# Mask rows of a decoder layer: loaded first, filled by two engines in smaller steps

### What is the reference?

```python
x = _layernorm(x + _L0_attn_ref(x, ...))    # scores masked where j < i
x = _layernorm(x + _L0_xattn_ref(x, ctx))   # scores masked where |i - j| > 64
x = _layernorm(x + _L0_ffn_ref(x, ...))     # top 2 of 8 experts, silu(u) * v
```

### What does the change do?

The table `marks` gets a load and a semaphore of its own, right behind xT and the qkv weights. DVE fills the mask rows of q and k in four copies, one for each ring slot (a pair of batches): the first pair's two early, the second pair's between the first batches' maxima. ACT fills those of x1 (four steps, one ring slot each) and ctx (four, half a ring slot each). TensorE waits for the fills of the slot that it reads. One wait of `gate_tanh` is dropped. All turn numbers of all plans change, the load order too.

```diff
 SYNC_PLAN = {
-    ("load_ctxT",): (0, 17, 178, ...),
-    ("load_xT",): (1, 15, 56, ...),
-    ("load_qkv_weights",): (2,),
-    ("load_constants", 0): (4,),
+    ("load_xT",): (0, 7, 47, ...),
+    ("load_qkv_weights",): (1,),
+    ("load_marks",): (2,),
+    ("load_ctxT",): (3, 54, 134, ...),
+    ("load_constants", 3): (8,),
+    ("load_constants", 0): (24,),
...
 SCALAR_PLAN = {
-    ("qk_middle",): (27, 37, 62, 79, ...),
+    ("qk_middle",): (21, 31, 57, 82, ...),
+    ("cross_marks", 0): (25,),
+    ("cross_marks", 1): (33,),
+    ("cross_marks", 2): (36,),
+    ("cross_marks", 3): (44,),
+    ("cross_marks", 4): (52,),
+    ("cross_marks", 5): (75,),
+    ("cross_marks", 6): (85,),
+    ("cross_marks", 7): (116,),
-    ("exponential", 0, 0): (126, 175, 224, ...),
+    ("exponential", 0, 0): (132, 166, 228, ...),
...
 VECTOR_PLAN = {
-    ("qk_rest", 0): (23, 32, 60, 72, ...),
-    ("set_marks", 0): (26,),
-    ("set_marks", 1): (35,),
-    ("set_marks", 2): (44,),
-    ("set_marks", 3): (49,),
-    ("split_expert_weights", 0): (54,),
-    ("maximum", 0, 0): (69, 99, ...),
+    ("set_marks", 0): (12,),
+    ("qk_rest", 0): (16, 26, 53, 73, ...),
+    ("set_marks", 1): (19,),
+    ("split_expert_weights", 0): (38,),
+    ("maximum", 0, 0): (64, 87, ...),
+    ("set_marks", 2): (102,),
+    ("set_marks", 3): (120,),
...
-    CONSTANTS = (4, 3, 4, 3)
+    CONSTANTS = (3, 3, 4, 3)
...
+                elif step == "load_marks":
+                    sp.dma_start(marks[TERMS * HD:], mask_rows.rearrange("i s r n -> r (i s) n")[:, :, 0:P])\
+                        .then_inc(marks_in, 16)
...
-                    if k == 0:
-                        pe.wait_ge(marks_set, 2 * i + 2)
+                    if i == 0 and k in (0, 2):
+                        pe.wait_ge(marks_set, k + 2)
+                    if i == 1 and k < 4:
+                        pe.wait_ge(cross_marks_set, (3, 4, 7, 8)[k])
...
+                elif step == "cross_marks":
+                    n, = which
+                    name, m, half = (("x1", 0, 0), ("ctx", 0, 0), ("ctx", 0, 1), ("x1", 1, 0),
+                                     ("x1", 2, 0), ("ctx", 1, 0), ("ctx", 1, 1), ("x1", 3, 0))[n]
+                    if n == 0:
+                        act.wait_ge(marks_in, 16)
+                    if name == "x1":
+                        rows = slice(TERMS * HD, KS)
+                        dst, row = stack["x1"][rows, m], marks[rows, 2, None, :]
+                    else:
+                        rows = slice(TERMS * HD, KS + 2)
+                        dst = stack["ctx"][rows, m, 8 * half:8 * half + 8].rearrange("r h (b n) -> r (h b) n", n=P)
+                        row = marks[rows, 3, None, :]
+                    act.copy(dst, row.broadcast_to(dst.shape)).then_inc(cross_marks_set, 1)
...
                     act.wait_ge(gate_step, GATE_STEPS * k + 3)
-                    wait(act, gate_step, GATE_STEPS * k - 1)
...
-                name, rows = (("q", MR), ("k", MR + 2), ("x1", MR), ("ctx", MR + 2))[n]
+                name, rows = (("q", MR), ("k", MR + 2))[n % 2]
                 rows = slice(TERMS * HD, TERMS * HD + rows)
                 if n == 0:
-                    dve.wait_ge(consts_in[0], 16 * CONSTANTS[0])
-                dst = stack[name][rows].rearrange("r g h n -> r (g h n)").rearrange("r (x n) -> r x n", n=P)
-                dve.tensor_copy(dst, marks[rows, n, None, :].broadcast_to([dst.shape[0], dst.shape[1], P]))\
-                    .then_inc(marks_set, 1)
+                    dve.wait_ge(marks_in, 16)
+                dst = stack[name][rows, n // 2].rearrange("r h (b n) -> r h b n", n=P)
+                dve.tensor_copy(dst, marks[rows, n % 2, None, None, :].broadcast_to(dst.shape)).then_inc(marks_set, 1)
```

More of the change, by code:

```diff
@@ L61 @@
[L61 to L65, removed]
+    ("load_xT",): (0, 7, 47, 129, 214, 388, 485, 844),
@@ new lines @@
+    ("load_qkv_weights",): (1,),
+    ("load_marks",): (2,),
+    ("load_ctxT",): (3, 54, 134, 393, 683, 957, 1283, 1516),
+    ("load_constants", 3): (8,),
+    ("load_constants", 0): (24,),
+    ("stack_qk",): (29, 37, 69, 95, 183, 219, 300, 355, 498, 592, 741, 818, 1134, 1165, 1349, 1433),
+    ("load_constants", 1): (48,),
+    ("stack_ctx",): (56, 137, 558, 798, 1004, 1258, 1568, 1852),
+    ("load_x",): (88, 113, 296, 463, 654, 1032, 1211, 1662),
+    ("stack_max1",): (112, 127, 211, 243, 352, 432, 554, 686, 847, 951, 1096, 1201, 1377, 1467, 1653, 1785),
@@ L66 @@
+    ("load_ctx",): (117, 260, 397, 690, 958, 1197, 1372, 1779),
+    ("load_constants", 2): (247,),
+    ("stack_x1",): (265, 329, 435, 525, 620, 776, 881, 1038, 1103, 1302, 1405, 1540, 1693, 1798, 1907, 1995),
+    ("stack_max2",): (382, 468, 588, 674, 775, 907, 1099, 1194, 1335, 1465, 1605, 1775, 1845, 1946, 2049, 2075),
+    ("store",): (910, 1030, 1061, 1330, 1375, 1656, 1722, 1782, 1821, 2013, 2015, 2080, 2154, 2193, 2210, 2216),
 }
 TENSOR_PLAN = {
-    ("project_qk", 0): (13, 18, 42, 46, 88, 98, 202, 216, 354, 396, 535, 548, 874, 908, 1152, 1181),
@@ L69 @@
[L69 to L104, removed]
@@ L115 @@
[L115 to L119, removed]
+    ("project_qk", 0): (9, 13, 32, 51, 83, 109, 192, 244, 354, 370, 497, 541, 831, 845, 1082, 1105),
@@ new lines @@
+    ("project_qk", 1): (11, 15, 41, 63, 106, 115, 217, 252, 359, 399, 521, 563, 837, 851, 1090, 1123),
+    ("project_v",): (39, 46, 93, 148, 171, 280, 303, 327, 430, 695, 730, 973, 1315, 1436, 1447, 1694),
+    ("scores", 0, 0): (58, 80, 126, 157, 257, 295, 436, 501, 645, 799, 995, 1055, 1220, 1299, 1480, 1689),
+    ("scores", 0, 1): (60, 89, 130, 181, 267, 301, 440, 507, 652, 805, 1002, 1074, 1222, 1313, 1485, 1690),
+    ("fine_mask", 0, 0): (61, 81, 128, 167, 261, 298, 437, 510, 649, 807, 998, 1062, 1229, 1301, 1492, 1700),
@@ new lines @@
+    ("fine_mask", 0, 1): (62, 91, 143, 185, 275, 309, 442, 514, 668, 808, 1008, 1101, 1243, 1318, 1499, 1701),
+    ("scores", 0, 2): (66, 100, 140, 191, 271, 342, 448, 557, 706, 913, 1031, 1136, 1253, 1344, 1572, 1724),
+    ("scores", 0, 3): (68, 104, 152, 213, 285, 362, 486, 572, 744, 915, 1054, 1141, 1279, 1365, 1604, 1730),
+    ("fine_mask", 0, 2): (70, 101, 144, 207, 277, 347, 451, 562, 723, 920, 1042, 1148, 1263, 1352, 1585, 1726),
+    ("fine_mask", 0, 3): (71, 105, 155, 216, 289, 366, 493, 574, 752, 921, 1060, 1155, 1284, 1381, 1611, 1733),
@@ new lines @@
+    ("value_bias",): (74,),
+    ("max_transpose", 0): (92, 121, 184, 232, 308, 426, 519, 610, 793, 943, 1089, 1170, 1319, 1445, 1636, 1776),
+    ("scores_T", 0, 0): (124, 160, 226, 266, 367, 457, 582, 710, 917, 1043, 1172, 1297, 1439, 1562, 1674, 1825),
+    ("scores_T", 0, 1): (133, 161, 229, 269, 375, 476, 612, 714, 938, 1078, 1174, 1310, 1472, 1575, 1713, 1832),
+    ("scores_T", 0, 2): (139, 176, 234, 284, 379, 482, 613, 735, 944, 1080, 1204, 1332, 1482, 1595, 1731, 1844),
+    ("scores_T", 0, 3): (145, 180, 250, 291, 389, 494, 624, 737, 960, 1130, 1209, 1346, 1501, 1625, 1753, 1847),
@@ new lines @@
+    ("weigh", 0, 0): (163, 203, 262, 335, 410, 511, 634, 753, 981, 1146, 1227, 1382, 1535, 1634, 1766, 1885),
+    ("weigh", 0, 1): (165, 205, 276, 337, 413, 534, 638, 756, 984, 1149, 1240, 1412, 1538, 1637, 1770, 1886),
+    ("weigh", 0, 2): (168, 208, 307, 345, 415, 536, 639, 759, 987, 1152, 1241, 1415, 1542, 1663, 1771, 1889),
+    ("weigh", 0, 3): (170, 210, 310, 346, 416, 550, 650, 792, 989, 1153, 1244, 1418, 1545, 1665, 1774, 1892),
+    ("tokens", 0): (177, 221, 323, 391, 444, 576, 669, 842, 1005, 1166, 1266, 1432, 1559, 1675, 1788, 1909),
@@ new lines @@
+    ("att_transpose", 0): (189, 227, 340, 443, 456, 595, 781, 875, 1035, 1187, 1329, 1464, 1576, 1688, 1811, 1927),
+    ("project", 0): (196, 238, 348, 453, 471, 615, 794, 888, 1045, 1196, 1355, 1475, 1590, 1716, 1827, 1941),
+    ("transpose_x1",): (237, 292, 395, 481, 556, 709, 824, 967, 1077, 1269, 1387, 1520, 1624, 1764, 1881, 1968),
+    ("scores", 1, 0): (315, 376, 488, 583, 675, 821, 931, 1097, 1176, 1364, 1466, 1607, 1746, 1851, 1949, 2027),
+    ("fine_mask", 1, 0): (317, 385, 492, 600, 677, 826, 933, 1100, 1178, 1380, 1470, 1613, 1749, 1857, 1951, 2029),
@@ new lines @@
+    ("scores", 1, 1): (319, 381, 528, 597, 684, 823, 940, 1112, 1177, 1395, 1514, 1630, 1761, 1860, 1985, 2030),
+    ("fine_mask", 1, 1): (322, 386, 533, 603, 693, 827, 942, 1116, 1179, 1413, 1537, 1633, 1765, 1890, 1999, 2043),
+    ("scores", 1, 2): (331, 403, 531, 626, 689, 855, 962, 1114, 1189, 1410, 1517, 1660, 1792, 1894, 1989, 2051),
+    ("scores", 1, 3): (332, 420, 546, 631, 711, 856, 968, 1128, 1260, 1429, 1557, 1744, 1813, 1914, 2019, 2056),
+    ("fine_mask", 1, 2): (334, 409, 538, 633, 694, 865, 983, 1121, 1191, 1414, 1544, 1667, 1809, 1918, 2004, 2053),
@@ new lines @@
+    ("fine_mask", 1, 3): (339, 425, 549, 636, 725, 873, 991, 1129, 1264, 1446, 1580, 1747, 1815, 1919, 2022, 2058),
+    ("max_transpose", 1): (364, 460, 575, 667, 762, 897, 1009, 1157, 1282, 1458, 1598, 1769, 1839, 1937, 2042, 2071),
```

(125 more changed lines are left out.)

104 lines of the change are left out of this document (27 added, 77 removed), and 3 rows, old and new, of the table SCALAR_PLAN.

### Where does the old version spend its time?

The page is one execution under the profiler, slowest core; times in us unless marked ns, Lnnn a source line. Parts: engine busy times, 40 slices in busy tenths (PEclk is TensorE's granted clock), DMA queues, the critical chain, the costliest instruction groups (busy, mean ns, idle before and its releaser), DMA issues.

```text
span 374.1 us, 10476 instructions; the slowest of 8 cores (365.4 to 374.1 us)
## 1 busy us (share of the span) xinstructions
PE 338.0 (90%) x3716; PEld 266.1 (71%) x3716; DVE 269.1 (72%) x617; ACT 192.4 (51%) x457; POOL 236.2 (63%) x455
## 2 busy tenths in 40 slices
PE   0665899999799999999999999999999999998994
...
DVE  5797344597447868968985888778788777766664
ACT  3413165845565767544666566655554654526330
POOL 5376165886677787557867786767585667618321
PEclk9875659999789999999999999999999999989999
...
GB/s 180 206 236 192 141 158 175 149 204 125 119 56 174 161 44 159 141 103 71 83 116 190 70 60 117 183 116 37 109 24 38 88 59 59 30 29 3 16 17 28
DMA packets 48541, 39.89 MB, mean 107 GB/s; under 512 B 6889, under 2 KB 45929, under 8 KB 48489
## 3 DMA queue, kind: packets, MB, share of 16 engines
...
## 4 chain that ended last, share of the span: by engine, by line
PE 63%; SPq 13%; DVE 7%; issue 6%; DMA 5%; POOL 4%; ACT 2%; POOLq 0%; ACTq 0%; DVEq 0%
PE bank_l L688 11%; PE bank_s L577 7%; PE bank_t L609 7%; PE bank_o L623 6%; SPq L460 6%; PE bank_l L707 5%; SPq L468 5%; PE bank_l L543 5%; PE bank_s L588 4%; PE bank_s L651 3%; PE bank_l L556 3%; PE bank_o L632 2%; PE bank_l L651 2%; PE bank_x L639 2%; DMA stack_ctx<-part_ctx 2%
## 5 line engine op out<-in xcount | busy, mean ns | idle before, releaser
L903 DVE TENSOR_REDUCE negmax<-bank_s 128x4 f32<-128x512 f32 x128 | 85.3, 681 | 25.1 <-PE bank_s L588 24.3
L821 ACT ACTIVATE probs<-bank_t 128x512 f32<-128x512 f32 x128 | 73.0, 600 | 22.4 <-PE bank_t L609 18.9
L1088 POOL TENSOR_SCALAR_AFFINE_SELECT probs<-probs 128x512 f32<-128x512 f32 x64 | 40.8, 652 | 14.6 <-ACT probs L821 14.2
L623 PE MATMUL bank_o<-probs,val 128*32 128x128 f32 x1024 | 43.1, 282 | 0.0
L543 PE MATMUL bank_l<-xT_hl,wqkv_hl 128*128 128x256 f32 x192 | 32.9, 324 | 9.3 <-DVE wqkv_hl L882 9.3
L543 PEld LDWEIGHTS bank_l<-xT_hl,wqkv_hl 128*128 128x128 f32 x192 | 28.7, 224 | 10.9 <-issue 10.4
L577 PE MATMUL bank_s<-stack_k,stack_q 99*128 99x128 bf16 x256 | 28.2, 239 | 6.4 <-DMA stack_k<-part_k 4.0
L1093 POOL TENSOR_SCALAR_AFFINE_SELECT probs<-probs 128x256 f32<-128x256 f32 x64 | 28.5, 445 | 8.5 <-ACT probs L821 8.3
L707 PE MATMUL bank_l<-wo_sb,hid 128*128 128x256 f32 x128 | 31.2, 386 | 0.8 <-ACT hid L870 0.7
L1112 POOL TENSOR_TENSOR rstd<-vareps,mhalf 128x1 f32<-128x1 f32 x48 | 27.3, 569 | 4.1
L1109 POOL TENSOR_SCALAR vareps<-meanvar 128x1 f32<-128x1 f32 x48 | 10.6, 221 | 29.7 <-DVE meanvar L943 29.7
...
## 6 DMA issues: line engine op xcount, KB each, us to landing
...
```

Of the source, the lines that this page charges most:

```text
L623: mm = pe.matmul(bank_o[VW * a:VW * a + VW, u * P:(u + 1) * P], val[:, k % 4, HPU * u + a, :], probs[:, u, a, :], start=True, stop=True, t ...
L821: act.activation(probs[:, u].rearrange("p a n -> p (a n)"), bank_t[u % 2][:], ACT.Exp, scale=SCALE).then_inc(exped[i], 1)
L903: dve.tensor_reduce(negmax[i][:, HPU * u:HPU * (u + 1)], bank_s[u % 2][:].rearrange("p (a n) -> p a n", a=HPU), AX_X, ALU.max, negate=True ...
L1088: pool.affine_select(out=pr, in_=pr, compare_op=ALU.is_ge, fill=0.0, base=0, pattern=[[0, HPU], [-1, P]], channel_multiplier=1).then_inc(m ...
```

### How long did it take before?

| | before |
|---|---|
| time, median of 3 runs | 374.73 us (374.42 to 375.06) |
| profiled execution: time / span of its slowest core | 375.85 / 374.1 us |
| spans of the 8 cores | 365.4 to 374.1 us |
| PE / PEld busy | 338.0 (90%) / 266.1 (71%) us |
| DVE / ACT / POOL busy | 269.1 / 192.4 / 236.2 us |
| chain that ended last | PE 63%, SPq 13%, DVE 7%, issue 6%, DMA 5%, POOL 4%, ACT 2% |

### What was predicted before the run?

The prediction took a nearly always busy TensorE as the bound, leaving only the ends: 374.7 - 3.4 (earlier k issue) - 2 (earlier splits and maxima) + 1 (steps delayed by ACT fills) = 370.3 us, range 365.5 to 375.3.

### Faster or slower?

Faster: a run takes 3.5% less time than it did.

The change takes the kernel to 361.82 us (359.54 to 362.91, 4 runs) against 374.89 us for the kernel before (374.42 to 375.06): a ratio of 0.9646, 95% interval 0.9616 to 0.9676. The profiled execution after took 362.35 us, with a span of 360.6 us on its slowest core.

A forecast was written before the change was run, and what follows sets the result against it.

The forecast's parts named there:

- only the ends can give much: Whole span: TensorE is busy 279.45 of 286 us from 54 to 340 us, so little can be gained there.
- the new turns at zero: Saturated middle: the new turn numbers were put at zero gain or loss.
- GpSimd held up by VectorE's fill: Opening: without VectorE's fill beside it, GpSimd's k split takes 1.15 instead of 3.22 us; k issue near 20.5, not 23.92.
- and the first scores with it: Opening: the k stack is issued 3.4 us earlier, and the first scores begin earlier by as much.
- The ACT fills: Eight added fills, at most 2.5 us each, 20 us in all, mostly in ACT's idle time; 1 us charged for delays.
- The 2 us credited for earlier maxima: Opening: VectorE's weight splits and maxima come earlier and close part of TensorE's 7.5 us idle; 2 us gained.
- The strongest way to the other side: Middle: new turns or an ACT fill before an exponential make TensorE wait, some 5 us, about 376 us; chance slower 0.20.

### Why was the prediction wrong?

The main cause of the gain is the re-planned order of all steps, the load order among them, and not the mask fills that the change is named for. With the new fills alone in the old order the kernel took 379.4 us, 1.0% more than before; with the new order and the old four full fills it took 362.9 us, against 361.8 us with both.

- **The failed step: "only the ends can give much", and the new turns at zero.** From 54 to 340 us TensorE was busy for 279.45 of 286 us, and the forecast read this as a floor that no order could lower. After, the same 3,716 matmuls are busy for 325.2 us instead of 338.0, with idle time nearly unchanged (35.4 against 36.1). In that stretch itself it runs 3,356 matmuls in 275.93 us of busy time, where it ran 3,303 in 279.45 (all kinds counted alike). A busy engine was not an engine at its peak. Busy time times the core's mean granted clock, a rough estimate of the work at full clock, is 319.4 us before (clock 0.945) and 310.9 after (0.956): some 8.5 us less work and some 4 us from the clock. The work changed with the passages between full matmuls and tiled ones, which use 32 of the array's 128 columns: 107 in the new list, 154 in the old. With each fine mask put back right behind its scores in the new list, 164 passages, the kernel took 371.8 us, 10.0 us more, and was busy 339.6 us. The Trainium skill, TensorEngine Tiling (Array Packing), section Tiling Modes, says that a change of tiling mode drains TensorE; the trace agrees, with 1.00 us for two score steps and their masks apart and 0.69 us joined.

- **Passages alone are not the gain.** Moving 35 masks in the old order (119 passages) lowered busy time by 7.0 us, of which the same estimate leaves 2.6 us when the clock is taken out, and added 6.9 us of idle time: 375.7 us, no change. Moving 21 masks and 17 weighing steps (116 passages) gave 381.6 us, 1.4% slower. The new order has fewer passages and no more idle time; that both come together is what the re-planning did. Of the 13.1 us, some 10 hang on where the masks stand in the new list. The other 3 us remain with 164 passages in it, 10 more than before, so they come from the rest of the new order. Between the profiles of the kernel before and that one (masks apart), the work at full clock rises by 4.6 us by the estimate, the clock gives back 3.0 us, and idle time falls by 6.5 us (29.6 against 36.1); which step of the new order does this stays open.

- **GpSimd held up by VectorE's fill: right, and worth nothing by itself.** The forecast had the split of k fall from 3.22 to 1.15 us and the k stack issued near 20.5 us. With the fills alone, in the old order, it took 1.16 us and the issue began at 20.97. The Trainium skill, SBUF — State Buffer, section Who interferes with whom, says that a VectorE copy in a two-port mode and GpSimd exclude each other for the whole instruction. The trace agrees: the split took 3.22 us beside a fill and 1.16 us without one; in which mode the copy ran no trace shows.

- **"... and the first scores with it": failed.** With the fills alone the first scores began at 29.83 us, before at 29.68. The k stack's DMAs met a full queue: 4.7 us from issue to landing instead of 2.4, at a DMA share of 1.12 from 24 to 30 us instead of 0.70. The forecast followed the chain to the issue and took the landing time as fixed. With the new order and the old fills, issued at about the same time (20.62 us), the first scores began at 26.55 us; the new list leaves about 1.15 MB of other loads until after the first stacks. That the load order does this is the likeliest reading; it was not run by itself.

- **The ACT fills: the size was overstated, the place mattered.** The forecast allowed at most 2.5 us each; they take 1.9 us. With the new fills in the old order TensorE's idle time rose from 36.1 to 377.8 - 336.8 = 41.0 us; which of the fills does it no run shows. In the new order they cost nothing that can be seen: 361.8 us with them, 362.9 with the old ones. The 2 us credited for earlier maxima are not shown either: TensorE's idle time from 27 to 54 us was 7.5 us before, 6.4 after and 8.9 with the fills alone.

- **The clock** was left out of the sum. From 27 to 54 us the granted clock went from 0.61 to 0.75 of full speed, between its two levels of 1.2 and 2.4 GHz; before, TensorE had stood idle for 3.96 us ahead of its first scores, and from 30 to 43 us its clock was 0.50, the lower level. By the estimate above the clock makes some 4 us of the 12.8 us of busy time. It does not bring the gain by itself: the kernel with 35 masks moved in the old order had a mean clock of 0.957 on its slowest core, as high as the kernel after, and took 375.7 us.

- **The strongest way to the other side** (new turns that make TensorE wait in the middle) happened in the kernels whose old lists were changed by hand, 375.7 to 381.6 us with idle times of 41.0 to 48.0 us, and not in the one that was re-planned.
